# Routing in a three-part image kernel: raw centred logits on 128 partitions, tokens normalised on GpSimd

## The chip, the cores and the metric

One NeuronCore of a Trainium2 chip runs the whole program. The metric is the device time of one execution in microseconds, as the median of several executions.

## What is computed

The input is four images of 128 channels, 64 by 64. Each goes through three blocks, each with a residual connection: a contextual attention on a grouped-normalised, half-resolution image (matched patches pasted back), a self-attention of four heads over 4096 tokens behind a layer norm, and a mixture of experts. The change lies in the last one's routing, which is, cut to what matters (`x` is the layer-normalised token matrix, Bn x 4096 x 128):

```
logits = einsum('bsd,ed->bse', x, gate_w) + gate_b        # 64 experts
probs = softmax(logits, axis=1)                           # over the 4096 tokens
vals, idx = top_k(probs.transpose(0, 2, 1), 8)            # of each expert
pooled = einsum('bked,bke->bed', gathered, topv)          # weighted sum of its 8 tokens
h = gelu(concat(pooled, 1) @ weight1);  out = concat(h, 1) @ weight2
result at token s: sum over the experts that chose s of out * its weight
```

## The kernel before, in words

The program is written engine by engine in blocks, with semaphores by hand; nothing schedules it. After a setup block, a loop over four images runs four stages, each closed by a barrier of all engines (`clear_all`, L93): contextual attention, `normalize_and_project`, `self_attention`, and `route_to_experts` (L481). After the loop `experts` (L1307) runs once over all images. `X` holds the image, 128 channels by 4096 tokens; `NT` is 32 tiles of 128 tokens, `NC` 8 banks of 512 columns, `ps` all of PSUM.

`route_to_experts` before the change, engine by engine:

- TensorE turns X's 32 tiles so that tokens lie on the partitions (`ln_tensor`, L173), waits for the normalised tokens and turns them back (`ln_tensor_back`, L185), multiplies by the gate weights with the experts as 64 output partitions (L522), does the small matmul of the group statistics (L341), turns the 64 x 4096 selection in 32 pieces (L530) and sums the chosen tokens, 32 matmuls of two records each into one accumulator (pooling, L537).
- ScalarE copies the turned tokens out of PSUM (L193), takes the root of the variances (L196), copies the tokens turned back (L199), adds the gate bias (L545), takes the exponentials with their sum over 4096 columns (L547, L548), scales the selection in four quarters (L553), takes the root for the next image's normalisation (L354), copies the turned selection (L557) and makes six column-shifted copies of the half-resolution image, three of its high part and three of its low part (`shift_columns`, L378, L380).
- VectorE takes mean and variance of each token (L208, L211), a reciprocal and a Newton step, normalises 32 tiles (L219), finds the eight largest logits of each expert (L570, L572), takes the channel statistics of the next image (`channel_statistics`, L333), replaces the eight in the exponentials by zero (L577), subtracts the result from them in four quarters (L581), so that only the chosen ones are left, and prepares the next image (`group_variance`, `normalize_channels`, L363 to L369). It ends with the copy of the pooled vectors (L585).
- GpSimd clears margins (`clear_margins`, L322 to L325) and is idle after that.
- SyncE stores X to scratch, loads the next image into X once all tokens are turned (L511), and stores the selection once it is scaled (L513).

The next stage reads the half-resolution parts and their shifted copies, so that all of this must be done at the barrier.

## Time and profile before

| | us |
|---|---|
| median of 3 runs | 3394.1 (3393.44 to 3394.42) |
| the profiled execution, its own time | 3392.37 |
| its span, first to last instruction | 3390.6 |
| TensorE busy | 3044.8 (90%) |
| VectorE busy | 2604.7 (77%) |
| ScalarE busy | 2444.8 (72%) |
| GpSimd busy | 232.2 (7%) |
| mean granted clock of TensorE | 0.937 |

The profile is of one execution. PE is TensorE's matmuls and PEld its weight loads, DVE is VectorE, ACT ScalarE, POOL GpSimd and SP SyncE; Lxx is a line of the kernel. Granted clock 1.00 is 2.4 GHz and 0.50 is 1.2 GHz. The shares are averages over stages with different limits; the routing stage is some 63 us of each image's 800.

### The profile page before, as it was taken

The numbers are of one execution on the slowest core, as the hardware profiler recorded it, in microseconds if no ns is written. First come the engines' busy times: TensorE is split into PE (matmuls) and PEld (weight loads), VectorE is DVE, ScalarE is ACT, GpSimd is POOL, SyncE is SP. The second block draws the span as 40 slices with busy tenths as digits, with TensorE's granted clock in tenths as the row PEclk, the third lists the DMA queues.
The fourth block names the chain that finished last, engine by engine and source line by source line (L and its number), as shares of the span: only waits on it lengthen the run. The fifth ranks groups of instructions, "written<-read, shape, count | busy, mean of one in ns | idle before, by whom it ended". The sixth has DMA issues, their size and how long they took to land. (4 is left out here: it accounts for less than half of the span.)

```text
span 3390.6 us, 60487 instructions
## 1 busy us (share of the span) xinstructions
PE 3044.8 (90%) x25663; PEld 1388.6 (41%) x25663; DVE 2604.7 (77%) x2621; ACT 2444.8 (72%) x2990; POOL 232.2 (7%) x323
## 2 busy tenths in 40 slices
PE   5789999995978999997878999999688999999678
PEld 4643333334834333333654333333473433333345
DVE  4847998996657989988574899899675789989823
ACT  3329999994417999996534999998541999999520
POOL 1000000000000000000000000000000000000000
PEclk9899999996988999998788999999698999999779
DMA  0004565551002555553000555554100345555389
GB/s 29 0 1 107 126 129 116 123 126 63 1 0 63 116 122 126 118 127 103 14 0 13 114 128 120 121 127 104 63 1 0 85 112 127 122 121 123 85 299 361
DMA packets 66032, 325.12 MB, mean 96 GB/s; under 512 B 15488, under 2 KB 15904, under 8 KB 34512
## 3 DMA queue, kind: packets, MB, share of 16 engines
q0 software_dynamic: 36608, 251.67, 33.5%
q1 hardware_dynamic: 27984, 60.97, 5.3%
q10 hardware_dynamic: 1152, 8.39, 0.6%
q8 instruction: 211, 3.46, 0.4%
q14 instruction: 77, 0.63, 0.1%
HBM read 64.69 MB, written 21.43 MB: 25 GB/s over the span
## 5 line engine op out<-in xcount | busy, mean ns | idle before, releaser
L1256 DVE TENSOR_TENSOR S<-S,ring 128x2048 f32<-128x2048 f32 x736 | 1686.8, 2292 | 208.0 <-ACT ring L1235 157.5
L1235 ACT ACTIVATE ring<-ps 128x1536 f32<-128x1536 f32 x1024 | 1483.4, 1449 | 0.0
L1168 PE MATMUL ps<-ring,V 128*32 128x512 f32 x8192 | 1085.3, 606 | 12.4 <-DVE inverse_over_qlo L1264 12.4
L1233 ACT ACTIVATE ring<-ps 128x512 f32<-128x512 f32 x1024 | 612.3, 598 | 69.6 <-PE ps L1157 67.5
L1157 PEld LDWEIGHTS ps<-qhi,khi 32*128 32x128 f32 x4096 | 197.4, 183 | 877.0 <-ACT ring L1233 815.0
L1157 PE MATMUL ps<-qhi,khi 32*128 32x512 f32 x4096 | 522.0, 499 | 20.4 <-ACT ring L1233 12.1
L1157 PE MATMUL ps<-qlo,khi 32*128 32x512 f32 x4096 | 416.8, 394 | 0.0
L1157 PE MATMUL ps<-qhi,klo 32*128 32x512 f32 x4096 | 414.8, 393 | 0.0
L1168 PEld LDWEIGHTS ps<-ring,V 128*32 128x32 f32 x8192 | 165.8, 108 | 400.0 <-issue 360.2
L1142 POOL DMA_DIRECT2D M<-ring x192 | 161.3, 840 | 1450.9 <-ACT ring L1235 767.8
L1157 PEld LDWEIGHTS ps<-qlo,khi 32*128 32x128 f32 x4096 | 201.3, 185 | 40.0
L1157 PEld LDWEIGHTS ps<-qhi,klo 32*128 32x128 f32 x4096 | 201.1, 186 | 0.0
L832 PE MATMUL ps<-C,XT 128*128 128x512 f32 x448 | 192.9, 592 | 0.0
L776 PE MATMUL ps<-low_hi,shifted 128*128 128x256 f32 (+2 forms) x864 | 192.6, 377 | 0.0
L193 ACT ACTIVATE ring<-ps 128x512 f32<-128x512 f32 x32 | 16.1, 629 | 226.6 <-PE ps L173 226.6
L776 PEld LDWEIGHTS ps<-low_hi,shifted 128*128 128x128 f32 x864 | 152.4, 200 | 25.3
L756 DVE SCALAR_TENSOR_TENSOR X<-ps,X 128x512 f32<-128x512 f32 x32 | 22.1, 692 | 147.7 <-PE ps L832 147.7
L832 PEld LDWEIGHTS ps<-C,XT 128*128 128x128 f32 x448 | 85.1, 190 | 107.1 <-issue 105.5
L859 ACT ACTIVATE xg<-ps 128x896 f32<-128x896 f32 (+6 forms) x28 | 16.8, 599 | 134.7 <-PE ps L784 121.0
L1253 DVE TENSOR_TENSOR S<-ring 128x2048 f32<-128x2048 f32 x32 | 73.1, 2286 | 50.9 <-ACT ring L1235 50.9
L884 ACT ACTIVATE stage<-ps,mmT 128x128 f32<-128x128 f32 x256 | 69.6, 387 | 51.0 <-PE ps L794 50.8
L776 PE MATMUL ps<-low_lo,shifted 128*128 128x512 f32 (+2 forms) x432 | 94.5, 372 | 0.0
(256 smaller groups left out, 2495.5 us busy)
## 6 DMA issues: line engine op xcount, KB each, us to landing
M<-ring POOLq DMA_DIRECT2D x224, 1024.0 KB, 7.3
W<-in_L_ffn_weight_dram POOLq DMA_DIRECT2D x16, 1024.0 KB, 10.4
W<-in_L_ffn_weight_dram SPq DMA_DIRECT2D x16, 1024.0 KB, 15.8
X<-in_x_dram SPq DMA_DIRECT2D x20, 512.0 KB, 5.4
t_scratch<-X SPq DMA_DIRECT2D x4, 2048.0 KB, 7.7
inverse_over_qlo<-zi_scratch SPq DMA_DIRECT2D x112, 64.0 KB, 4.7
tin<-t_scratch SPq DMA_DIRECT2D x3, 2048.0 KB, 12.5
out_dram<-tin ACTq DMA_DIRECT2D x6, 1024.0 KB, 6.6
```

What stands on the lines that cost most here:

```text
L756: nc.vector.scalar_tensor_tensor(half, ps[:, 4 * a + 2 * i + n, :].rearrange("p (r c) -> p r c", c=LOW), 0.25, half, ALU.mult, ALU.add).th ...
L776: last = nc.tensor.matmul(ps[:, 2 * (pt % 2) + n, (lo - 4 * n) * P:BANK], shifted[wt][v][:, pt + u, :, :].rearrange("p q c -> p (q c)"), w ...
L832: last = nc.tensor.matmul(ps[:, 4 * a + 2 * i + n, :], XT[:, a, i, t, :], (C[i][:, 16 * n + 1 + a:16 * n + 17 + a, t, :] if t < LT - 1 els ...
L859: nc.scalar.activation(kept[:, at:at + n], ps[:, s:s + 2, :].rearrange("p a n -> p (a n)")[:, (l + 1) * P:LT * P], ACT.Copy).then_inc(sem( ...
L884: ins = nc.scalar.activation(stage[q % 2][:, :, lt, 1:1 + LOW], turned, ACT.Copy, scale=mmT[:, lt:lt + 1])
L1142: pool.dma_start(M[:, i % 2, :], PR[:, t % PBUFS, :], accum_op=ALU.add).then_inc(sem("tile_moved"), 16)
L1157: last = nc.tensor.matmul(ps[:, wide_bank(t) + h - 1 if h else 0, :], key[rows, kt * P:(kt + 1) * P], query[rows, block(i)], start=(k == 0 ...
L1168: last = nc.tensor.matmul(ps[h * D:(h + 1) * D, 7, :], V[:, kt, h * D:(h + 1) * D], PR[:, t % PBUFS, h * BANK:(h + 1) * BANK], start=(kt = ...
L1233: nc.scalar.activation(PR[:, t % PBUFS, 0:BANK], ps[:, 0, :], ACT.Exp, scale=SCALE1).then_inc(sem("exp_done"), 1)
L1235: nc.scalar.activation(PR[:, t % PBUFS, BANK:H * BANK], ps[:, s:s + 3, :].rearrange("p a n -> p (a n)"), ACT.Exp, scale=SCALE1).then_inc(s ...
L1253: nc.vector.tensor_tensor(dst, PR[:, first % PBUFS, :], PR[:, t % PBUFS, :], ALU.add).then_inc(sem("tile_added"), 1)
L1256: nc.vector.tensor_tensor(dst, dst, PR[:, t % PBUFS, :], ALU.add).then_inc(sem("tile_added"), 1)
```

## The change

The gate weights are centred once in the setup (each expert's mean over the 128 channels is taken off), so that the raw token times the centred gate, times the token's inverse root of variance, is the product of the normalised token and the gate. TensorE therefore multiplies each raw tile right behind its transpose, with X as the stationary operand and tokens as output partitions. VectorE scales these 32 x 64 logits per token in four operations, and TensorE turns them, two tiles side by side, to 128 partitions: expert by half of the tokens. From there on every wide step covers 2048 columns on 128 partitions instead of 4096 on 64.

The eight largest are then of a half. Their negatives are exchanged between the partitions by two small transposes; the comparison with the other half's list in rising order tells which of the eight are among the top eight of both (`mine`), and the sums of the two halves are added by a small matmul with `pairs`.

GpSimd normalises the 32 tiles that the pooling matmuls read. It also makes two of the six shifted copies (`shift_rest`); ScalarE makes four (`shift_most`). Half of the channel statistics (`channel_statistics` now takes the bank to begin with, and `part_statistics` the banks of the other half) moves behind the subtractions, the group statistics' matmul into the middle of pooling, the root behind the copies of the selection, the load of the next image behind the raw logits, and the setup loads the gate bias twice and waits for ten loads instead of nine.

```diff
+        def shift_most(act):
+
+            for k, v in ((0, 0), (0, 1), (0, 2), (1, 0)):
+                if v == 0:
+                    act.wait_ge(sem("parts_ready"), k + 1)
+                cols, into = (first.low_hi, first.low_lo)[k][:, :, v:v + LOW].bitcast(f32), first.shifted[k][v]
+                nc.scalar.activation(into[:, 0:LT], cols[:, 0:LOW].rearrange("p (q t) c -> p t q c", t=LT), ACT.Copy)
+                for r in (LT, LT + 1):
+                    ins = nc.scalar.activation(into[:, r], cols[:, r:r + LT * (ROWS - 1) + 1:LT], ACT.Copy)
+                ins.then_inc(sem("shifted_ready"), 1)
+
+        def shift_rest(pool):
+
+            pool.wait_ge(sem("parts_ready"), 2)
+            for v in (1, 2):
+                cols, into = first.low_lo[:, :, v:v + LOW].bitcast(f32), first.shifted[1][v]
+                nc.gpsimd.tensor_copy(into[:, 0:LT], cols[:, 0:LOW].rearrange("p (q t) c -> p t q c", t=LT))
+                for r in (LT, LT + 1):
+                    ins = nc.gpsimd.tensor_copy(into[:, r], cols[:, r:r + LT * (ROWS - 1) + 1:LT])
+                ins.then_inc(sem("low_shifted"), 1)
...
+                    chain(nc.vector.tensor_reduce(gmean[:], gw[:], AX.X, ALU.add))
+                    chain(nc.vector.tensor_scalar(gmean[:], gmean[:], 1.0 / P, None, ALU.mult))
+                    nc.vector.tensor_scalar(gw[:], gw[:], gmean[:], None, ALU.subtract).then_inc(sem("gate_centred"), 1)
...
+                    for h in range(2):
+                        nc.vector.tensor_tensor(pairs[:, h * E:(h + 1) * E], ident[:, 0:E], ident[:, E:P], ALU.add).then_inc(sem("ready_a"), 1)
...
-                        sp.wait_ge(sem("ln_tr"), NC)
+                        sp.wait_ge(sem("raw_logits"), 4)
...
                     @block.tensor
                     def _(pe):
-                        ln_tensor(pe)
-                        ln_tensor_back(pe, tok)
+
                         for g in range(NC):
-                            pe.wait_ge(sem("ln_out"), NC if g >= 4 else g + 1)
-                            nc.tensor.matmul(ps[0:E, g, :], wgT[:], xnT[:, g * BANK:(g + 1) * BANK],
-                                             start=True, stop=True).then_inc(sem("logits_ready"), 1)
-                        pe.wait_ge(sem("logits_out"), NC)
-                        group_statistics(pe)
-
-                        for j in range(NT):
-                            if j % 8 == 0:
-                                pe.wait_ge(sem("scaled"), j // 8 + 1)
-                            last = nc.tensor.transpose(ps[:, j // 8, (j % 8) * E:(j % 8 + 1) * E], rest[:, j * P:(j + 1) * P], ident[0:E, 0:E])
-                            if j % 8 == 7:
+                            if g >= 4:
+                                pe.wait_ge(sem("ln_raw"), g - 3)
+                            for r in range(4):
+                                j = 4 * g + r
+                                last = nc.tensor.transpose(ps[:, g % 4, r * P:(r + 1) * P], X[:, j * P:(j + 1) * P], ident[:])
+                            last.then_inc(sem("ln_tr"), 1)
+                            for r in range(4):
+                                j = 4 * g + r
+                                last = nc.tensor.matmul(ps[:, 4 + j // 8, (j % 8) * E:(j % 8 + 1) * E], X[:, j * P:(j + 1) * P], wgT[:],
+                                                        start=True, stop=True)
+                            if g % 2:
+                                last.then_inc(sem("raw_logits"), 1)
+
+                        for k in range(HT):
+                            if k % 8 == 0:
+                                pe.wait_ge(sem("tokens_scaled"), 2 + k // 8 * 2)
+                            last = nc.tensor.transpose(ps[:, k // 4, (k % 4) * P:(k % 4 + 1) * P], scaledT[:, k].rearrange("p h e -> p (h e)"), ident[:])
+                            if k % 4 == 3:
+                                last.then_inc(sem("logits_ready"), 1)
+
+                        pe.wait_ge(sem("top_ready"), 1)
+                        nc.tensor.transpose(ps[0:8, 4, 0:P], low[:], ident[:]).then_inc(sem("best_turned"), 1)
+                        pe.wait_ge(sem("best_swapped"), 2)
+                        nc.tensor.transpose(ps[:, 5, 0:8], swapped[:], ident[0:8, 0:8]).then_inc(sem("best_back"), 1)
+                        pe.wait_ge(sem("probs_ready"), 1)
+                        nc.tensor.matmul(ps[:, 6, 0:1], pairs[:], zsum[:], start=True, stop=True).then_inc(sem("sums_paired"), 1)
+
+                        for k in range(HT):
+                            if k % 4 == 0:
+                                pe.wait_ge(sem("scaled"), k // 4 + 1)
+                            last = nc.tensor.transpose(ps[:, k // 4, (k % 4) * P:(k % 4 + 1) * P], rest[:, k * P:(k + 1) * P], ident[:])
+                            if k % 4 == 3:
                                 last.then_inc(sem("turned_sel"), 1)
 
-                        for j in range(NT):
-                            if j % 8 == 0:
-                                pe.wait_ge(sem("kept_sel"), j // 8 + 1)
-                            last = nc.tensor.matmul(ps[:, 4, 0:E], tok[:, j, :], selT[:, j, :], start=(j == 0), stop=(j == NT - 1))
+                        for k in range(HT):
+                            if k % 4 == 0:
+                                pe.wait_ge(sem("kept_sel"), k // 4 + 1)
+                            pe.wait_ge(sem("tokens_normed"), HT + k + 1)
+                            for h in range(2):
+                                last = nc.tensor.matmul(ps[:, 4, 0:E], tok[:, HT * h + k, :], selT[:, k, h, :],
+                                                        start=(k == 0 and h == 0), stop=(k == HT - 1 and h == 1))
+                            if k == 3:
+                                group_statistics(pe)
                         last.then_inc(sem("pooled_done"), 1)
 
                     @block.scalar
                     def _(act):
-                        ln_scalar(act, tok, w[:], y[:], xnT)
                         for g in range(NC):
-                            act.wait_ge(sem("logits_ready"), g + 1)
-                            nc.scalar.activation(logit[:, g * BANK:(g + 1) * BANK], ps[0:E, g, :], ACT.Identity, bias=bg[:]).then_inc(sem("logits_out"), 1)
-                        act.wait_ge(sem("top_ready"), 1)
+                            act.wait_ge(sem("ln_tr"), g + 1)
+                            nc.scalar.activation(tok[:, 4 * g:4 * g + 4, :], ps[:, g % 4, :].rearrange("p (r n) -> p r n", n=P),
+                                                 ACT.Copy).then_inc(sem("ln_raw"), 1)
+                        act.wait_ge(sem("ln_var"), 1)
+                        nc.scalar.activation(y[:], w[:], ACT.Sqrt).then_inc(sem("ln_root"), 1)
+                        for k in range(4):
+                            act.wait_ge(sem("logits_ready"), k + 1)
+                            nc.scalar.activation(logit[:, k * BANK:(k + 1) * BANK], ps[:, k, :], ACT.Identity, bias=bg[:]).then_inc(sem("logits_out"), 1)
+                        act.wait_ge(sem("spread_ready"), 1)
                         nc.scalar.activation(topp[:], top[:], ACT.Exp, bias=nmax[:])
                         nc.scalar.activation(prob[:], logit[:], ACT.Exp, bias=nmax[:], accum_out=zsum[:]).then_inc(sem("probs_ready"), 1)
 
                         for k in range(4):
                             act.wait_ge(sem("selected"), k + 2)
...
-                        group_root(act)
                         for k in range(4):
                             act.wait_ge(sem("turned_sel"), k + 1)
-                            nc.scalar.activation(selT[:, 8 * k:8 * k + 8, :], ps[:, k, :].rearrange("p (r n) -> p r n", n=E), ACT.Copy).then_inc(sem("kept_sel"), 1)
-                        shift_columns(act)
+                            nc.scalar.activation(selT[:, 4 * k:4 * k + 4].rearrange("p r h e -> p r (h e)"),
+                                                 ps[:, k, :].rearrange("p (r n) -> p r n", n=P), ACT.Copy).then_inc(sem("kept_sel"), 1)
+                        group_root(act)
+                        shift_most(act)
 
                     @block.gpsimd
                     def _(pool):
                         clear_margins(pool)
+                        pool.wait_ge(sem("tokens_scaled"), 1)
+                        for k in range(HT):
+                            for h in range(2):
+                                j = HT * h + k
+                                nc.gpsimd.tensor_scalar(tok[:, j, :], tok[:, j, :], mv[:, j, 0:1], y[:, j:j + 1],
+                                                        ALU.subtract, ALU.mult).then_inc(sem("tokens_normed"), 1)
+                        shift_rest(pool)
 
                     @block.vector
                     def _(dve):
                         chain = chain_of(dve, sem("chain_dve"))
-                        ln_vector(dve, chain, tok, st, mv, w, y, t)
                         for g in range(NC):
-                            dve.wait_ge(sem("logits_out"), g + 1)
-                            last = nc.vector.max(out=best[:, g, :], in_=logit[:, g * BANK:(g + 1) * BANK])
+                            dve.wait_ge(sem("ln_raw"), g + 1)
+                            for r in range(4):
+                                last = nc.vector.bn_stats(st[:, 4 * g + r, :], tok[:, 4 * g + r, :])
+                        chain(last)
+                        for j in range(NT):
+                            last = nc.vector.bn_aggr(mv[:, j, :], st[:, j, :])
+                        chain(last)
+                        nc.vector.tensor_scalar(w[:], mv[:, :, 1], LN_EPS, None, ALU.add).then_inc(sem("ln_var"), 1)
+                        dve.wait_ge(sem("ln_root"), 1)
+                        chain(nc.vector.reciprocal(y[:], y[:]))
+                        newton_rsqrt(dve, chain, y[:], w[:], t[:])
+                        for c in (0, 2, 1, 3):
+                            dve.wait_ge(sem("raw_logits"), c + 1)
+                            each = y[:, 8 * c:8 * c + 8].rearrange("p (j o) -> p j o", o=1).broadcast_to([P, 8, E])
+                            nc.vector.tensor_tensor(scaledT[:, c % 2 * 8:c % 2 * 8 + 8, c // 2, :], ps[:, 4 + c, :].rearrange("p (j e) -> p j e", e=E),
+                                                    each, ALU.mult).then_inc(sem("tokens_scaled"), 1)
+                        for k in range(4):
+                            dve.wait_ge(sem("logits_out"), k + 1)
+                            last = nc.vector.max(out=best[:, k, :], in_=logit[:, k * BANK:(k + 1) * BANK])
                         chain(last)
                         chain(nc.vector.max(out=top[:], in_=best[:].rearrange("e g k -> e (g k)")))
-                        nc.vector.tensor_scalar(nmax[:], top[:, 0:1], -1.0, None, ALU.mult).then_inc(sem("top_ready"), 1)
-                        channel_statistics(dve, chain)
+
+                        nc.vector.tensor_scalar(low[:], top[:], -1.0, None, ALU.mult).then_inc(sem("top_ready"), 1)
+                        dve.wait_ge(sem("best_turned"), 1)
+                        for h in range(2):
+                            nc.vector.tensor_copy(swapped[:, h * E:(h + 1) * E], ps[0:8, 4, (1 - h) * E:(2 - h) * E]).then_inc(sem("best_swapped"), 1)
+                        dve.wait_ge(sem("best_back"), 1)
+                        nc.vector.tensor_tensor(nmax[:], ps[:, 5, 0:1], low[:, 0:1], ALU.min).then_inc(sem("spread_ready"), 1)
+
+
+                        chain(nc.vector.tensor_copy(other[:], ps[:, 5, 0:8]))
+                        chain(nc.vector.max(out=rising[:], in_=other[:]))
+                        nc.vector.tensor_tensor(mine[0:E], rising[0:E], low[0:E], ALU.is_ge)
+                        chain(nc.vector.tensor_tensor(mine[E:P], rising[E:P], low[E:P], ALU.is_gt))
+                        chain(part_statistics(dve, range(NC // 2)))
                         dve.wait_ge(sem("probs_ready"), 1)
+                        chain(nc.vector.tensor_tensor(topp[:], topp[:], mine[:], ALU.mult))
 
                         chain(nc.vector.match_replace(out=rest[:], in_to_replace=topp[:], in_values=prob[:], imm_value=0.0))
-                        nc.vector.reciprocal(rz[:], zsum[:]).then_inc(sem("selected"), 1)
+                        dve.wait_ge(sem("sums_paired"), 1)
+                        nc.vector.reciprocal(rz[:], ps[:, 6, 0:1]).then_inc(sem("selected"), 1)
                         for k in range(4):
-                            quarter = rest[:, k * QT:(k + 1) * QT]
-                            nc.vector.tensor_tensor(quarter, prob[:, k * QT:(k + 1) * QT], quarter, ALU.subtract).then_inc(sem("selected"), 1)
+                            quarter = rest[:, k * BANK:(k + 1) * BANK]
+                            nc.vector.tensor_tensor(quarter, prob[:, k * BANK:(k + 1) * BANK], quarter, ALU.subtract).then_inc(sem("selected"), 1)
+                        channel_statistics(dve, chain, NC // 2)
                         group_variance(dve, chain)
                         normalize_channels(dve, chain)
                         dve.wait_ge(sem("pooled_done"), 1)
```

Where the order of the instructions on TensorE changes, the whole routing stage before (`rest` is the selection, `selT` the turned one, `ge` the channel statistics):

```order
L173 MATMUL ps<-ident,X 128x128 x32
L185 MATMUL ps<-ident,tok 128x128 x32
L522 MATMUL ps<-xnT,wgT 64x512 x8
L341 MATMUL ps<-ge,gmat 128x2
L530 MATMUL ps<-ident,rest 128x64 x32
L537 MATMUL ps<-selT,tok 128x64 x32
```

and with the change, from its last group of transposes on (seven pairs of the first two rows stand ahead of them):

```order
L567 MATMUL ps<-ident,X 128x128 x4
L571 MATMUL ps<-wgT,X 128x64 x4
L579 MATMUL ps<-ident,scaledT 128x128 x16
L584 MATMUL ps<-ident,low_top 8x128
L586 MATMUL ps<-ident,swapped 128x8
L588 MATMUL ps<-zsum,pairs 128x1
L593 MATMUL ps<-ident,rest 128x128 x16
L602 MATMUL ps<-selT,tok 128x64 x8
L346 MATMUL ps<-ge,gmat 128x2
L602 MATMUL ps<-selT,tok 128x64 x24
```

The gate's product has moved into the first transposes and taken pooling's shape, the transposes back are gone, and the group statistics stand behind a quarter of pooling.

On GpSimd the stage before is the four clears:

```order
L322 MEMSET xg 128x64
L323 MEMSET low_hi 128x1156
L324 MEMSET low_lo 128x1156
L325 MEMSET sq 128x1156
```

and with the change, behind the same four:

```order
L641 TENSOR_SCALAR tok<-tok,mv,y 128x128 [waits tokens_scaled]
L641 TENSOR_SCALAR tok<-tok,mv,y 128x128 x31
L404 CAST shifted<-low_lo 128x1024 [waits parts_ready]
L406 CAST shifted<-low_lo 128x128 x2
L404 CAST shifted<-low_lo 128x1024
L406 CAST shifted<-low_lo 128x128 x2
```

The shifted copies are queued behind all 32 tiles.

## Rows read from the trace of the kernel before

**Rows 1.** The page: costliest groups, busy and mean ns; issues, KB and us to landing.

```profile
L756 DVE SCALAR_TENSOR_TENSOR X<-ps,X 128x512 f32<-128x512 f32 x32 | 22.1, 692 | 147.7 <-PE ps L832 147.7
...
X<-in_x_dram SPq DMA_DIRECT2D x20, 512.0 KB, 5.4
```

**Rows 2.** Order of time, image 0's routing stage: start us, busy us, engine, line, operation.

```profile
778.12 6.24 PE L173 MATMUL ps<-ident,X 128*128 128x128 f32 x32 [1.84 <-PEq L96]
...
779.24 0.60 ACT L193 ACTIVATE tok<-ps 128x512 f32<-128x512 f32 x1 [15.52 <-PE ps L173]
779.87 6.68 DVE L208 BATCH_NORM_STATS2 st<-tok 128x6 f32<-128x128 f32 x32 [3.07 <-ACT tok L193]
...
787.03 1.94 SPq L319 DMA_DIRECT2D X<-in_x_dram  x4
...
790.61 8.30 DVE L219 TENSOR_SCALAR tok<-tok,mv,y 128x128 f32<-128x128 f32 x32
...
807.38 0.69 DVE L570 MAX8 best<-logit 64x8 f32<-64x512 f32 x1 [0.17 <-ACT logit L545]
...
808.35 0.14 DVE L573 TENSOR_SCALAR nmax<-top 64x1 f32<-64x1 f32 x1
808.42 4.82 DVE L333 BATCH_NORM_STATS2 gst<-X 128x6 f32<-128x512 f32 x8
...
808.86 3.69 ACT L548 ACTIVATE prob<-logit,nmax 64x4096 f32<-64x4096 f32 x1
...
814.08 4.40 DVE L577 MATCH_REPLACE8 rest<-topp,prob 64x4096 f32<-64x4096 f32 x1
...
814.24 0.56 PE L341 MATMUL ps<-ge,gmat 128*128 128x2 f32 x2 [7.62 <-DVE ge L337]
...
818.60 4.60 DVE L581 TENSOR_TENSOR rest<-prob,rest 64x1024 f32<-64x1024 f32 x4
819.83 4.55 ACT L553 ACTIVATE rest<-rest,rzg 64x1024 f32<-64x1024 f32 x4 [7.18 <-DVE rest L581]
...
826.44 13.91 PE L537 MATMUL ps<-selT,tok 128*128 128x64 f32 x64 [0.88 <-ACT selT L557]
...
826.90 2.41 DVE L363 TENSOR_SCALAR xg<-X,gmv,gsm 128x4096 f32<-128x4096 f32 x1
...
830.08 1.07 ACT L378 ACTIVATE shifted<-low_hi 128x1024 fp32r<-128x1024 f32 x1 [2.23 <-DVE low_hi L366]
...
831.46 1.07 ACT L378 ACTIVATE shifted<-low_hi 128x1024 fp32r<-128x1024 f32 x1
...
840.48 0.27 DVE L585 COPY poolT<-ps 128x64 f32 x1 [8.17 <-PE ps L537]
```

**Rows 3.** Busy by stretches with the granted clock; the last row is the order of time.

```profile
core 0: us, PE busy (x) PEld busy (x) DVE busy (x) ACT busy (x) POOL busy (x), PEclk, DMA share, GB/s
214.20:217.90 3.70, 3.65 (x32) 3.48 (x32) 2.35 (x13) 2.98 (x7) 0.00 (x0) 1.00 0.02 4
778.10:783.40 5.30, 5.28 (x25) 5.30 (x26) 3.53 (x17) 3.00 (x5) 3.13 (x4) 0.50 0.82 345
783.40:784.50 1.10, 0.96 (x9) 0.72 (x7) 1.10 (x6) 0.99 (x3) 0.00 (x0) 1.00 0.62 253
826.40:840.40 14.00, 13.91 (x64) 13.72 (x64) 5.77 (x7) 9.76 (x21) 0.00 (x0) 0.50 0.28 57
...
246.08 7.31 PE L260 MATMUL ps<-wv,ring 128*128 128x128 f32 x64
```

**Rows 4.** Groups of instructions on POOL, whole program: busy and mean ns of one.

```profile
L323 POOL MEMSET low_hi<- 128x1156 f32 x5 | 5.4, 1077 | 0.0
...
L417 POOL TENSOR_SCALAR_AFFINE_SELECT gmat<-gmat 128x128 f32<-128x128 f32 x1 | 0.5, 530 | 0.1
...
L411 POOL TENSOR_SCALAR_AFFINE_SELECT ident<-ident 128x128 f32<-128x128 f32 x1 | 0.3, 287 | 0.2 <-POOL ident L410 0.2
...
L410 POOL MEMSET ident<- 128x128 f32 x1 | 0.2, 204 | 0.3 <-POOLq L1495 0.3
```

More of the change, by code:

```diff
@@ L325, in clear_margins, with part_statistics, channel_statistics @@
             nc.gpsimd.memset(first.sq[:], 0.0).then_inc(sem("margins"), 1)
-        def channel_statistics(dve, chain):
-            gst, gmv, ge2 = first.gst, first.gmv, first.ge2
-            for k in range(NC):
+        def part_statistics(dve, chunks):
+            for k in chunks:
                 if k % (NC // LOADS) == 0:
                     dve.wait_ge(sem(f"x_in{k * LOADS // NC}"), 16)
-                last = nc.vector.bn_stats(gst[:, k, :], X[:, k * BANK:(k + 1) * BANK])
-            chain(last)
+                last = nc.vector.bn_stats(first.gst[:, k, :], X[:, k * BANK:(k + 1) * BANK])
+            return last
+        def channel_statistics(dve, chain, begin=0):
+            gmv, ge2, gst = first.gmv, first.ge2, first.gst
+            chain(part_statistics(dve, range(begin, NC)))
             chain(nc.vector.bn_aggr(gmv[:], gst[:]))
@@ L452, in _ @@
                     chain = chain_of(dve, sem("chain_dve"))
-                    dve.wait_ge(sem("load"), 9 * 16)
+                    dve.wait_ge(sem("load"), 10 * 16)
                     w3 = wqkv[:].rearrange("p (n k) -> p n k", k=3)
```

50 lines of the change are left out of this document (31 added, 19 removed).

## The prediction

> **What bounds the kernel now.** I read the page first, then the order of time of one routing stage, then the clock by stretches. The first group shows two rows of the page, a line of VectorE's and one of the transfers [rows 1]; a stage that is taken once per image is small beside attention's groups, so shares of the span don't help here. The routing stage has to be read in order of time [rows 2]. Image 0's begins with TensorE's first transpose at 778.12 us and ends with the copy of the pooled vectors at 840.48 + 0.27 = 840.75. That is 62.6 us, four times in the program; below, "+" times count from 778.12. Nothing of the neighbouring stages overlaps it, since a barrier stands on both sides.
>
> In those rows the reader is to see one relay. The transposes take 6.24 us and VectorE's statistics follow at 6.68 / 32 = 0.21 us a tile. The inverse roots are ready when the normalising begins, at 790.61 (+12.5). VectorE normalises for 8.30 us, and the tokens are turned back and multiplied by the gate beside and after it; the top eight are known at 808.49 (+30.4). The exponential takes 3.69 us but VectorE fills that time with channel statistics, the replacement starts at 814.08 (+36.0), and four subtractions run at 4.60 / 4 = 1.15. Scaling ends at 824.38 (+46.3) and pooling runs from 826.44 to 840.35 (+48.3 to +62.2). VectorE and ScalarE are done with the next image's preparation by about +60, so TensorE's pooling sets the end.
>
> TensorE's price depends on its clock [rows 3]. All of pooling ran at a granted 0.50 (1.2 GHz) although TensorE was busy 13.91 of 14.00 us. The transposes at the stage's start stood at 0.50 for 5.3 us, then at 1.00. Prices at 1.00 come from attention's preparation.
>
> **The change, part by part,** in the order of time.
>
> 1. TensorE's front now holds 32 transposes and 32 matmuls with X as stationary and 64 columns moving. That is pooling's own shape, 13.91 / 32 = 0.435 us each at 0.50 [rows 2]. ScalarE's copies follow groups of four transposes at 0.85 us a group (5.3 us for 25 transposes at 0.50 is 0.21 each [rows 3]). A group of both is 0.85 + 1.74 = 2.59 us. The eighth group of transposes starts at 7 x 2.59 = +18.1. The first group's copy began 1.12 us after the stage did and the statistics 0.63 later [rows 2], so the last four tiles' statistics run +19.9 to +20.7. From the end of the statistics (786.55) to the roots (790.61) went 4.06 us: **roots at +24.8 instead of +12.5**, 12.3 lost. The clock is the choice here; I take 0.50 throughout, because the 0.50 stretch of pooling shows that this shape doesn't raise it, and two thirds of the front's time is this shape.
>
> 2. Removed behind that: VectorE's 8.30 us, 32 transposes back, eight copies and eight wide matmuls. Added: four multiplications from PSUM of 128x512, nearest row 0.69 us [rows 1], some 0.65 apart, to +27.5. TensorE starts after two of them (+26.2); four groups at 0.85 pace ScalarE's copy (0.60) and VectorE's maxima (0.69) [rows 2]; the last maximum ends at +31.3, the eight are merged by +31.7. The halves are then exchanged: a transpose, two PSUM copies, a transpose, a minimum. None is in the trace; small VectorE operations take 0.14 [rows 2], and TensorE's small one 0.56. Bounds: 0.14 x 3 + 2 x 0.3 = 1.0 and 0.14 x 3 + 2 x 0.56 + four hand-overs of 0.25 = 2.5; I take 1.55. **The shift is known at +33.2 instead of +30.4**: of the 12.3 lost, 9.5 are back.
>
> 3. On 128 partitions the wide steps halve. The exponential: 3.69 becomes about 1.9 (with what precedes it, done by +35.7). VectorE has only half of the channel statistics left as cover (4.82 / 2 = 2.4) but four small operations more (0.8), and is ready at +36.7, 1 us behind ScalarE. Replacement 4.40 / 2 + 0.15, the reciprocal 0.15, four subtractions at 0.62 (half of 1.15 and a fixed part): +41.6. Scaling's last quarter ends at +42.3 **instead of +46.3**.
>
> 4. TensorE turns 16 tiles for 32; the last four after the last quarter, to +43.2. ScalarE's order has changed too: the selection is copied before the root, so pooling no longer waits for the root's table load. **Pooling starts at +43.2 instead of +48.3.** It keeps its 13.91 us and has the group statistics' 0.56 in its middle: end +57.7, with VectorE's copy +58.0.
>
> 5. Beside pooling: the other half of the channel statistics (2.4) now stands behind the subtractions. TensorE reaches the group statistics after eight matmuls, at +46.7, when VectorE's part (+45.0) is done. Variance, root and Newton step as before, the normalised image from +49.3 (2.41), high part, squares and low part as before, complete at +54.7. ScalarE shifts four of six copies, 1.38 apart [rows 2], from +52.5: +58.0.
>
> 6. POOL has two new duties [rows 4]. It normalises 32 tiles of 128x128, beginning at +25.5; the matmul of pair k waits for 17 + k of them. No such operation is in the trace; the nearest rows of that size are a memset (0.20) and a select (0.29 to 0.53). I take 0.40: done at +38.3, before pooling begins. Then it makes the last two shifted copies, queued behind the tiles and behind VectorE's low part. Bounds for one set (1024 and twice 128 columns): by the memset 1.0 + 0.4 = 1.4; by the select's 0.53 / 0.20 over the memset 3.7. I take 2.1, the ratio 0.29 / 0.20 of the plain one, so +54.8 + 4.1 = **+58.9, and that is the new end of the stage**: 3.7 us less than 62.6.
>
> 7. SyncE starts the next image's load when the raw logits are done (+20.9, was +8.9). Four transfers of 512 KB, issued within 1.94 us, 5.4 us to landing each: in by +28.2, wanted at about +34 [rows 1, 2]. The selection's store becomes two and ends well before pooling. Nothing.
>
> 8. The setup, once: one DMA issue more (SyncE's four issues take 1.94 / 4 = 0.49 each [rows 2]) ahead of what everything waits for, three gate operations of 0.15 to 0.3 and two additions, all on VectorE's chain: +1.7.
>
> Sum: 4 x (-3.7) + 1.7 = -13.1 on the profiled execution's own 3392.4, which lies 1.7 below the median of the runs shown (3394.1): **3379 us**. A measurement of this kernel can tell 0.2% (6.8 us) from no change.
>
> **The rivals.**
> - *The clock rises in the front.* For: transposes alone raised it after 5.3 us, and a quarter to a third of the front is transposes [rows 3]. Against: pooling's 14 us at 0.50. At 1.00 a transpose is 3.65 / 32 = 0.114 and a matmul, in two records, 2 x 7.31 / 64 = 0.228. A group then takes 1.37; two groups at 0.50 and six at 1.00 make 13.4 instead of 20.7 us, and everything behind moves with it, POOL too (done at +31). 4 x 7.3 = 29 us: 3350. The Trainium skill, TensorE: Matmul & The Clock Gate, Part 1, says that activity releases the throttle and advises keeping the engine continuously busy; by that rule this front, which never pauses, is the rival's case. The fully busy pooling at 0.50 speaks against reading it so simply. Chance 0.16.
> - *The tail eats it.* If a set of shifted copies costs POOL its upper bound of 3.7, the stage ends at +62.2; 4 x (-0.4) + 1.7: 3392, no change. For: nothing but ScalarE's 1.38 for the same set, a faster engine at this. Chance 0.12.
> - *Slower: POOL's normalising becomes the bound.* Two scalars per partition and a semaphore with each tile could make 1.2 us of one. Then the tiles end at +25.5 + 38.4 = +63.9, and the two sets of copies, queued behind them, at +68.0: 5.4 us later than now, 4 x 5.4 + 1.7 = 23, 3415. It decides from about 1.0 us a tile, five times the memset and twice the slowest select. The Trainium skill, GPSIMD Engine Reference, section 4.1, gives elementwise work to VectorE, and section 8 warns of contention with VectorE's two-input operations; its ratio of 1.96 on VectorE's 0.26 a tile would be an estimate of 0.51 us, still hidden. Chance 0.07.
>
> **How the numbers follow.** Forecast 0.62, the clock 0.16, the tail 0.12, slower 0.07, which leaves 0.03 for what I haven't seen. The predicted time is the forecast's. Its own bounds (exchange 1.0 to 2.5, copies 1.4 to 3.7 with ScalarE's +58.0 as the floor, setup) are 3374 to 3388. The range reaches down past the clock's case and up to just short of the tail's: 3347 to 3391, leaving out about 0.17. Faster by over 0.2% (below 3387.3): nearly all of the forecast and the clock, 0.77. Within: the tail and a rest, 0.14. Slower: 0.09.
>
> **What would show it.** Right: the granted clock at 0.50 through 20.7 us of front; roots near +24.8; POOL's tiles done by +40; pooling from +43; the last instruction before the barrier POOL's copy near +59. Wrong: 1.00 in the front; waits of the pooling matmuls on POOL's tiles; a wait of VectorE for the exchange of well over 2 us; POOL's copies far from 2 us a set.

## The result and the profile after

The changed kernel took **3364.4 us** (median of 4 runs, 3360.0 to 3368.5), the kernel before, run beside it, 3393.8 (3392.4 to 3394.4): a ratio of 0.9912, interval 0.990 to 0.9924, 29.4 us faster. The forecast was 3379, 14.8 faster: the direction was right, the size half of what came. The profiled execution took 3364.6 us with a span of 3362.8.

The stage of image 1 starts at 1575.43. Below, "+" times count from a stage's first transpose, and a stage ends where POOL's memset of `stage` opens the next one; before, that stood at +64.3 in image 0 and at +64.1 in images 1 and 2 (image 3 has none). The first view is the order of time (start us, busy us, engine, line, operation, names, count, idle time before and its releaser), in answer to [rows 2].

```profile
1575.43 1.08 PE L567 MATMUL ps<-ident,X 128*128 128x128 f32 x4 [1.88 <-PEq L96]
...
1576.31 1.81 PE L571 MATMUL ps<-wgT,X 128*128 128x64 f32 x8
...
1577.91 1.06 PE L567 MATMUL ps<-ident,X 128*128 128x128 f32 x4
...
1583.67 1.19 PE L571 MATMUL ps<-wgT,X 128*128 128x64 f32 x8
...
1585.98 0.61 PE L567 MATMUL ps<-ident,X 128*128 128x128 f32 x4
...
1587.26 0.61 PE L567 MATMUL ps<-ident,X 128*128 128x128 f32 x4
...
1594.73 2.48 DVE L663 TENSOR_TENSOR scaledT<-ps,y 128x512 f32<-128x512 f32 x4
1595.53 30.59 POOL L641 TENSOR_SCALAR tok<-tok,mv,y 128x128 f32<-128x128 f32 x32 [16.98 <-DVE scaledT L663]
...
1601.46 0.17 DVE L671 TENSOR_SCALAR low_top<-top 128x8 f32<-128x8 f32 x1
...
1602.80 0.16 DVE L676 TENSOR_TENSOR nmax<-ps,low_top 128x1 f32<-128x1 f32 x1 [0.37 <-PE ps L586]
...
1606.67 2.27 DVE L687 MATCH_REPLACE8 rest<-topp,prob 128x2048 f32<-128x2048 f32 x1
...
1614.03 2.25 PE L602 MATMUL ps<-selT,tok 128*128 128x64 f32 x16
...
1618.60 2.47 DVE L368 TENSOR_SCALAR xg<-X,gmv,gsm 128x4096 f32<-128x4096 f32 x1
...
1624.63 2.63 PEld L602 LDWEIGHTS ps<-selT,tok 128*128 128x128 f32 x12 [2.57 <-POOL tok L641]
...
1626.08 1.06 POOL L404 CAST shifted<-low_lo 128x1024 fp32r<-128x1024 f32 x1
1627.10 0.52 POOL L406 CAST shifted<-low_lo 128x128 fp32r<-128x128 f32 x2
...
1627.58 0.27 DVE L697 COPY poolT<-ps 128x64 f32 x1 [3.51 <-PE ps L602]
...
1630.75 1.94 POOL L781 MEMSET stage<- 128x1088 f32 x2 [1.67 <-issue]
```

Three things are to be seen. The front's groups of transposes start at 1575.43 and 1577.91 (2.45 apart over the first four), and later at 1585.98 and 1587.26 (1.28 apart): the time of a group halves on the way. POOL's 32 tiles fill 30.59 us, from +20.1 to +50.7, and its shifted copies stand directly behind them, with no idle time in brackets. And the pooling matmuls end in waits for those tiles. The stage ends at +55.3.

The clock by stretches answers to [rows 3]; the first four rows are image 0's stage from its start at 780.63, the others image 1's.

```profile
core 0: us, PE busy (x) PEld busy (x) DVE busy (x) ACT busy (x) POOL busy (x), PEclk, DMA share, GB/s
780.60:799.00 18.40, 18.37 (x91) 18.40 (x91) 6.11 (x28) 4.26 (x8) 3.14 (x4) 0.50 0.28 115
...
802.40:809.20 6.80, 3.40 (x16) 3.27 (x16) 5.41 (x17) 2.14 (x4) 3.94 (x6) 0.50 0.72 258
812.70:822.90 10.20, 3.47 (x16) 3.38 (x17) 10.01 (x19) 5.79 (x10) 10.20 (x12) 0.50 0.00 0
822.90:829.70 6.80, 5.76 (x50) 5.48 (x48) 5.36 (x15) 2.58 (x5) 6.80 (x8) 1.00 0.66 157
...
1575.40:1584.00 8.60, 8.57 (x43) 8.60 (x43) 2.62 (x12) 1.88 (x4) 3.15 (x4) 0.50 0.59 246
1584.00:1594.30 10.30, 5.99 (x55) 5.85 (x55) 7.50 (x57) 4.41 (x7) 0.00 (x0) 1.00 0.29 97
1594.30:1614.70 20.40, 9.05 (x40) 8.18 (x41) 17.90 (x38) 10.94 (x16) 19.17 (x24) 0.50 0.21 67
1614.70:1621.60 6.90, 5.61 (x50) 5.50 (x50) 4.90 (x12) 1.65 (x3) 6.90 (x7) 0.99 0.47 116
```

The same front ran at 0.50 (1.2 GHz) for 18.4 us in image 0 and for 8.6 us in image 1; images 2 and 3 are like image 1. The pooling, all at 0.50 before, now runs at 1.00 from its start in image 0 and from 0.7 us behind it in image 1, for some 7 us, and ends at 0.50. What the clock made of the stage (us after the stage's first transpose; image 0's tiles and copies are in the rows below, the rest from the order of time):

| | before | after, image 0 | after, images 1 to 3 |
|---|---|---|---|
| roots ready | 12.4 to 12.5 | 23.8 | 19.2 to 19.3 |
| replacement starts | 35.9 to 36.0 | 35.5 | 31.1 to 31.2 |
| pooling | 48.2 to 62.2 | 42.6 to 57.0 | 38.5 to 52.0 |
| last of POOL's tiles | - | 55.5 | 50.5 to 50.7 |
| POOL's last shifted copy | - | 58.5 | 53.4 to 53.7 |
| next stage opens (not in image 3) | 64.1 to 64.3 | 60.2 | 55.1 to 55.3 |

```profile
805.26 30.87 POOL L641 TENSOR_SCALAR tok<-tok,mv,y 128x128 f32<-128x128 f32 x32 [21.52 <-DVE scaledT L663]
836.09 1.05 POOL L404 CAST shifted<-low_lo 128x1024 fp32r<-128x1024 f32 x1
...
838.56 0.53 POOL L406 CAST shifted<-low_lo 128x128 fp32r<-128x128 f32 x2
840.81 1.95 POOL L781 MEMSET stage<- 128x1088 f32 x2 [1.72 <-issue]
```

So a stage saves 4.1 us in image 0, 8.8 in image 1 and 9.0 in image 2; with image 3, whose copies end like image 2's, taken as 9.0, that is 30.9 in all. The setup costs 1.44 (the opening memset at 49.07, was 47.63). What is left over to the span's difference of 27.8 lies where nothing was changed: 1.1 us lost on the way to the first stage and 3.4 behind the last, 2.8 won between the stages. Stretches at 0.50 lie on other work there; that they are the cause is not shown.

Finally POOL's groups and one line's account (minimum, median, maximum ns; who waited), in answer to [rows 4]:

```profile
L641 POOL TENSOR_SCALAR tok<-tok,mv,y 128x128 f32<-128x128 f32 x128 | 122.5, 968 | 72.3 <-DVE scaledT L663 72.3
...
L404 POOL CAST shifted<-low_lo 128x1024 fp32r<-128x1024 f32 x8 | 8.4, 1046 | 0.0
...
L406 POOL CAST shifted<-low_lo 128x128 fp32r<-128x128 f32 x16 | 4.2, 285 | 0.0
```

```profile
L641 POOL TENSOR_SCALAR tok<-tok,mv,y x128: 782/788/3367, 805.3 to 3202.3; 128x128 f32<-128x128 f32 x128
...
who waited for it (us, times):
  PE ps L602: 14.7, 8
  PEld ps L602: 8.8, 5
```

A tile's median is 0.788 us and its mean 0.968. In image 1, 27 of 32 take 0.78 to 0.80; the long ones lie where VectorE runs its wide operations from SBUF:

```profile
1618.49 6.08 POOL L641 TENSOR_SCALAR tok<-tok,mv,y 128x128 f32<-128x128 f32 x2
1618.60 2.47 DVE L368 TENSOR_SCALAR xg<-X,gmv,gsm 128x4096 f32<-128x4096 f32 x1
1621.11 0.69 DVE L371 CAST low_hi<-xg 128x1024 fp32r<-128x1024 f32 x1
```

Two tiles there take 6.08 us: one lasts as long as the normalised image is written, the next through the high part, the squares and the low part. The Trainium skill, SBUF — State Buffer, section "SBUF: two separate sides", says that VectorE (in an operation with two SBUF inputs or in a two-port mode) and GpSimd share a pair of ports, that whichever of the two starts first holds it for the whole instruction, and that the other waits. The trace agrees that one of them waits, but not on which: the GpSimd tile's record starts at 1618.49, 0.11 us ahead of VectorE's operation, and GpSimd was still the one held up, while VectorE's 2.47 us is 2.41 when POOL is idle.

### The profile page after: what moved, and what is told of

Its sections match the earlier page's. It is cut to its first block and busy times, and to the rows that moved or that the text cites. A ratio compares the mean times of both kernels' runs of the same rounds, so it can differ in the third digit from the quotient of the medians.

```text
span 3362.8 us, 60670 instructions
## 1 busy us (share of the span) xinstructions
PE 3020.6 (90%) x25743; PEld 1394.4 (41%) x25743; DVE 2564.2 (76%) x2530; ACT 2390.9 (71%) x2918; POOL 366.7 (11%) x475
## 5 line engine op out<-in xcount | busy, mean ns | idle before, releaser
L1269 PE MATMUL ps<-qhi,khi 32*128 32x512 f32 x4096 | 522.0, 499 | 20.6 <-ACT ring L1345 12.1
L641 POOL TENSOR_SCALAR tok<-tok,mv,y 128x128 f32<-128x128 f32 x128 | 122.5, 968 | 72.3 <-DVE scaledT L663 72.3
L1365 DVE TENSOR_TENSOR S<-ring 128x2048 f32<-128x2048 f32 x32 | 73.1, 2285 | 51.5 <-ACT ring L1347 51.5
## 6 DMA issues: line engine op xcount, KB each, us to landing
tin<-t_scratch SPq DMA_DIRECT2D x3, 2048.0 KB, 13.3
```

What stands on the lines that cost most here:

```text
L641: nc.gpsimd.tensor_scalar(tok[:, j, :], tok[:, j, :], mv[:, j, 0:1], y[:, j:j + 1], ALU.subtract, ALU.mult).then_inc(sem("tokens_normed"), 1)
L1269: last = nc.tensor.matmul(ps[:, wide_bank(t) + h - 1 if h else 0, :], key[rows, kt * P:(kt + 1) * P], query[rows, block(i)], start=(k == 0 ...
L1365: nc.vector.tensor_tensor(dst, PR[:, first % PBUFS, :], PR[:, t % PBUFS, :], ALU.add).then_inc(sem("tile_added"), 1)
```

## The experiments

**Theory 1**, after the result: the stage's end is POOL's chain (roots, 32 tiles at 0.97, two sets of copies at 1.5), and its start hangs on the front's clock. **The rival**: the new route of the logits sets the time and GpSimd's tiles are cover. Each kernel was timed beside the kernel before on one chip; the first four shared one (before 3393.1), the next four another (3393.1), the last had a third (3393.9). Differences between experiments on different chips, and to the changed kernel's 3364.4, are therefore good to a few us only.

### e1: the tiles left out

GpSimd's wait and loop (L637 to L642) and this wait of TensorE are gone, so that pooling sums raw tokens, neither centred nor scaled:

```
-                            pe.wait_ge(sem("tokens_normed"), HT + k + 1)
```

> The changed kernel without GpSimd's normalising: the pooling matmuls read raw tokens, so the kernel leaves out centring and scaling of the pooled tokens. Theory 1, GpSimd's 32 tiles (0.775 us each, more where VectorE blocks them) and the two shifted copies behind them end the stage: they end at 839.1 in image 0, while ScalarE's copies end at 836.6 already. Then each stage shortens by 2.5 us only and the next chain (subtractions, channel statistics, root, normalised image, shifted copies) takes over: about 3364 - 10 = 3354. No tensor-engine wait for tokens is left. Theory 2, the tiles are not what ends the stage (pooling itself or the preparation is): within 3 us of 3364.

**3355.5 us** (3355.0 to 3356.8; 0.9888, 0.9871 to 0.9904). The stages of images 0 and 1 end at +53.2 and +53.1, image 3's copies come as early, and image 2's stage, whose front stayed at 0.50 for 18.4 us, ends at +56.9. In the three with an early clock, pooling takes 7.9 us, from +38.2 to +46.1, and ScalarE's copies are last, at +51.5. So POOL's chain held the stage by 2.1 us with an early clock and 3.3 with a late one: the bound it took over, but with ScalarE and VectorE close behind.

### e2: the tiles on VectorE

```
+                        for j in range(NT):
+                            last = nc.vector.tensor_scalar(tok[:, j, :], tok[:, j, :], mv[:, j, 0:1], y[:, j:j + 1],
+                                                           ALU.subtract, ALU.mult)
+                        last.then_inc(sem("tokens_normed"), 1)
                         for k in range(4):
                             dve.wait_ge(sem("logits_out"), k + 1)
```

GpSimd's loop is gone, and pooling waits for the one signal.

> The changed kernel with the 32 tiles normalised on VectorE again (0.26 us each), right behind the scaled logits; GpSimd keeps only the two shifted copies. Theory 1: the relay through VectorE grows by 8.3 us, GpSimd's chain vanishes, so a stage ends 8.3 - 2.5 = 5.8 us later: 3364 + 23 = 3387, most of the change's gain gone. Theory 2 (the gain comes from the 128 partitions and the raw logits, GpSimd's part is worth little): 3364 to 3370.

**3381.0 us** (3380.0 to 3382.6; 0.9964, 0.9950 to 0.9978), with an early clock in all four fronts: roots +19.1, pooling +44.8 to +52.7, the stage's end +59.7, 4.5 behind the changed kernel's with an early clock. Here the tiles stand on the path of the maxima:

```profile
1597.57 8.29 DVE L661 TENSOR_SCALAR tok<-tok,mv,y 128x128 f32<-128x128 f32 x32
...
1605.76 2.48 DVE L666 MAX8 best<-logit 128x8 f32<-128x512 f32 x4
```

Of the 29.4 us, the move to GpSimd is worth 16.6 (3381.0 less 3364.4) although a tile costs POOL three times VectorE's 0.26. The rest of the change, raw logits and 128 partitions together, stands in e2 at 12.1 (3393.1 less 3381.0). The rival falls as far as the tiles go: they were cover and bound at once.

### e3: raw logits from 128 columns

The gate's matrix stands twice in `wgT`, and each of the front's matmuls but every eighth moves 128 columns, the later 64 of which the next one overwrites.

```
-                                last = nc.tensor.matmul(ps[:, 4 + j // 8, (j % 8) * E:(j % 8 + 1) * E], X[:, j * P:(j + 1) * P], wgT[:],
+                                wide = 1 if j % 8 == 7 else 2
+                                last = nc.tensor.matmul(ps[:, 4 + j // 8, (j % 8) * E:(j % 8 + wide) * E], X[:, j * P:(j + 1) * P], wgT[:, 0:wide * E],
```

> The raw-logit matmuls stream 128 columns (the gate weights twice, the second half of the result is overwritten by the next matmul) where they streamed 64; the stationary load of the same size stays. Theory A, the granted clock in the front follows what TensorE streams: it rises in image 0 too, about 5 us after the front's start as with the transposes alone in the kernel before, and stays at 1.00 to its end; roots at +17 to +18 in all images (now +23.8 in image 0, +19.3 in the others), each microsecond of it worth one at the stage's end: 6 + 3 x 1.5 = 10 us, 3354. Theory B, it depends on when the stage starts alone: image 0 stays at 0.50 through the front, and the time is 3364 within 4.

**3357.1 us** (3354.6 to 3358.3; 0.989, 0.9874 to 0.9907). In all four fronts the clock was up after 5.1 to 5.2 us:

```profile
1569.20:1574.40 5.20, 5.13 (x25) 5.16 (x26) 1.69 (x8) 1.20 (x2) 3.15 (x4) 0.50 0.83 347
1574.40:1584.70 10.30, 7.98 (x73) 7.84 (x72) 6.87 (x49) 4.87 (x7) 0.00 (x0) 1.00 0.15 54
```

Roots +17.8, tiles +18.6 to +49.5, the end +54.1 to +54.2: the tiles and the end moved with the roots, as theory 1 has it. Pooling did not profit: from +36.7 to +50.9 it ran at a granted 0.50 in all four images, as before the change, and the tiles and copies, last at +52.5, still covered it. An early clock in the front is thus no sign of the clock in pooling.

### e4: the tiles split between GpSimd and ScalarE

```
+                        nc.vector.scalar_tensor_tensor(shift[:], mv[:, :, 0], -1.0, y[:], ALU.mult, ALU.mult).then_inc(sem("shift_ready"), 1)
...
+                            nc.scalar.activation(tok[:, j, :], tok[:, j, :], ACT.Identity, bias=shift[:, j:j + 1],
+                                                 scale=y[:, j:j + 1]).then_inc(sem("act_normed"), 1)
```

GpSimd takes 14 tiles, ScalarE 6 after the roots and 12 behind the exponential, where it waits for VectorE; pooling waits once, for all.

> Nothing left out: the tiles are shared, GpSimd normalises 14, ScalarE 18 (0.3 us each as Identity with scale and bias, 6 while it waits for the turned logits, 12 behind the exponential; one more small VectorE operation makes the bias). Theory 1: GpSimd's tiles end 11 us after they begin, the stage ends with the preparation as without the tiles: 2.5 us less per image, 3354, unless ScalarE's 12 tiles (3.6 us) push the scaling of the selection, at most 1 us. Theory 2: no change, 3364 within 3.

**3359.8 us** (3354.7 to 3368.2; 0.9901, 0.9881 to 0.9922): not to be told from the changed kernel. The trace shows both halves of why. GpSimd is done at +30.9, and with an early clock the stage ends at +53.2 to +53.3, 2 us better. Image 1's front was late (0.50 for 18.3 us), its pooling ran at 0.50 from +43.1 to +57.3, and the end was +59.3. (In e1 a front as late was followed by pooling at 1.00, in 7.5 us.)

### e5: the transposes ahead of the matmuls

One line is added, so that the front is 32 transposes and then 32 matmuls:

```
                             last.then_inc(sem("ln_tr"), 1)
+                        for g in range(NC):
                             for r in range(4):
```

> The changed kernel with all 32 transposes ahead of all 32 raw-logit matmuls (nothing else): statistics and roots are ready at +12.5 as in the kernel before, the matmuls run beside them. Theory A (once up, the clock stays up through matmuls of this shape, as behind the rise in the interleaved fronts): it rises about 5 us after the start, raw logits done near +13.5, GpSimd's tiles from +13.5 to +44, its shifted copies to +47, and the preparation ends there too; 3364 - 3 x 6.4 - 11.4 = 3333. Theory B (this shape alone lets it fall, as pooling stood at 0.50): raw logits done near +19.5, the last scaled logits with them, the preparation ends at +51.7 as in images 1 to 3 now: 3352.

**3340.2 us** (3337.7 to 3341.8; 0.984, 0.9825 to 0.9855), 24 better than the changed kernel. The statistics no longer wait for matmuls between the transposes: roots at +12.4, where they were before the change. The clock was up at +4.9 to +5.1 in every image, and stayed up through the 32 matmuls:

```profile
1564.30:1569.30 5.00, 4.92 (x24) 4.95 (x25) 3.17 (x16) 2.78 (x5) 3.15 (x4) 0.51 0.87 364
1569.30:1577.60 8.30, 8.22 (x75) 8.08 (x73) 7.76 (x58) 3.30 (x6) 0.01 (x1) 1.00 0.09 37
```

The tiles still bound the stage: +13.2 to +44.0, the end at +48.6 to +48.7. Theory A's marks came, but its 3333 was missed by 7: the rest of an image took 736.4 to 736.6 us, where it took 733.3 to 734.6 in the changed kernel.

### e6: the normalised image on ScalarE

A test of the long tiles: `xg` is written by ScalarE (scale and bias), with VectorE waiting for it.

```
+            nc.scalar.activation(first.xg[:, 1:IMG + 1, :], X[:].rearrange("p (r c) -> p r c", c=IMG), ACT.Identity,
+                                 bias=first.gsm[:, 2:3], scale=first.gsm[:, 0:1]).then_inc(sem("xg_ready"), 1)
```

> The changed kernel with the next image's normalisation (4096 columns, 2.41 us on VectorE) made by ScalarE in the routing stage, one small VectorE operation more for its bias. Blocking theory (a GpSimd tile waits while VectorE runs an operation with two SBUF inputs or that fast one-input form, and else takes 0.78): the two tiles of 2.7 to 3.4 us that lie beside it vanish, unless a cast or a two-input operation meets a tile; the 32 tiles take about 26.5 us instead of 30.5. Rival (tiles at the end of the queue are slow for a reason of their own, the pooling matmuls' reads of the same tiles among them): long tiles stay at the same places in the queue.

One run: 3366.4 us. The 32 tiles take 26.1 us for 30.6, and the two long ones of 2.7 and 3.4 us are gone:

```profile
L651 POOL TENSOR_SCALAR tok<-tok,mv,y x128: 782/788/1911, 799.8 to 3197.4; 128x128 f32<-128x128 f32 x128
```

What stays is 1.91, where VectorE makes its four subtractions of `rest` (L702 there), each with two SBUF inputs. That supports the mechanism: a POOL tile lasts as long as VectorE's operations of that kind beside it. The high part, the squares and the low part moved behind the tiles too (1615.14 in image 1, with the tiles done at 1614.31), so the run doesn't say what each of them costs a tile. The time didn't gain, since ScalarE needs 3.80 us for what takes VectorE 2.41 and the copies then stood at +53.3.

### e7, e8 and e9: the edits together

e7 is the split of e4 and the width of e3, with pooling at 128 columns too (both halves' products, of which the wanted quarters are added at the end); e8 adds the order of e5; e9 is e4 and e5 alone, without any width. Beside the diffs above, the wide pooling is

```
-                                last = nc.tensor.matmul(ps[:, 4, 0:E], tok[:, HT * h + k, :], selT[:, k, h, :],
-                                                        start=(k == 0 and h == 0), stop=(k == HT - 1 and h == 1))
+                                last = nc.tensor.matmul(ps[:, 4 + h, 0:2 * E], tok[:, HT * h + k, :], selT[:, k].rearrange("p h e -> p (h e)"),
+                                                        start=(k == 0), stop=(k == HT - 1))
```

> Three edits together, nothing left out: tiles shared by GpSimd (14) and ScalarE (18), raw-logit matmuls 128 columns wide, and pooling 128 columns wide too (both halves' weights streamed, the half that is wanted kept of each). Theory 1 with the clock following what is streamed: roots at +17.8 in every image, GpSimd's tiles done by +30, pooling at 1.00 from +37 to +45, ScalarE's shifted copies end the stage at +50.2 in all four images (now +58.5 once, +53.6 thrice), 64.1 - 52 = 12.1 less per image than before: 3393 - 48 + 1 = 3346, with a spread between runs of 3 us or less, as no start finds a slow front. Theory B of the wide run would show slow pooling: 0.50 and end at +51 to +52, no better than 3352.

> The one before plus transposes ahead of matmuls. If the clock stays up: raw logits done near +13.5, everything behind the front 4.5 us earlier than there, stage end at +45.7: 3346 - 18 = 3328. If the wide matmuls let it fall: within 3 us of the one before.

> The changed kernel with two edits together: the 32 transposes of the front ahead of all 32 raw-logit matmuls, and the tokens split between GpSimd (14 tiles) and ScalarE (18). The matmuls keep their 64 columns; the kernel that had these two edits and all moving operands at 128 columns took 3330.3 us. Theory A (width only matters by the clock: a matmul of 64 columns takes as long as one of 128, and with the transposes in front the clock is already up after about 5 us, so width has nothing left to give; pooling into one bank saves the extra copy and sum of some 0.3 us an image): 3329 us, within 3 us of 3330.3, roots at +12.4 us. Theory B (the wide matmuls keep the clock up behind the front too, and that is worth something): the shared memory of the front's clock is lost in the second half of the stage, pooling goes from 7.9 to over 12 us in each image, 3340 us or more.

**e7: 3354.6 us** (3352.3 to 3356.7 in three runs, with a fourth of 5478.5 left out; 0.9878, 0.986 to 0.9896), a miss of 9. Its stages end at +52.3 to +52.5, 1.7 us ahead of e3's and with 2.5 us between the medians to show for it, from two chips (0.7 between the profiled spans). The rest of an image takes 736.2 us where it took 734.4 in e3 and 733.3 in the changed kernel. More work at 0.50 can be seen there, which fits and is not shown to be all of it. The stretch that begins some 93 us behind the routing stage lasts 20.5 us instead of 17.1, and one of 3.5 us stands in the next image's preparation, which ran at 1.00 in the changed kernel. The first two rows are e7, the last two the changed kernel, from the same places:

```profile
1713.60:1734.10 20.50, 7.43 (x15) 3.96 (x16) 18.58 (x23) 10.16 (x21) 1.89 (x2) 0.50 0.00 0
1792.10:1795.60 3.50, 3.50 (x17) 3.50 (x18) 1.81 (x9) 1.79 (x3) 0.00 (x0) 0.51 0.01 2
```

```profile
1724.00:1741.10 17.10, 4.99 (x12) 3.06 (x13) 15.19 (x20) 6.79 (x15) 1.89 (x2) 0.50 0.00 0
1801.70:1805.20 3.50, 2.25 (x21) 2.01 (x19) 3.50 (x19) 3.48 (x8) 0.00 (x0) 1.00 0.01 2
```

**e8: 3330.3 us** (3327.3 to 3331.3; 0.981, 0.9797 to 0.9824), as expected: roots +12.5, pooling +31.2 to +39.2, the end +46.1. **e9: 3325.6 us** (3324.8 to 3330.0; 0.9796, 0.9782 to 0.9809), the best of all, 68 us below the kernel before and 39 below the changed one. Its stage is e8's to within 0.1 us at every mark but the pooled copy (0.3 earlier), and the profiled spans are 3328.3 and 3328.5, so that the 4.7 us between the medians, from two chips and with intervals of the ratio that overlap, are not laid to the edit. Theory B of e9 falls: pooling kept its 7.9 us at 64 columns. Of the front's matmuls the two kernels have the same row, e8's first:

```profile
L577 PE MATMUL ps<-wgT,X 128*128 128x128 f32 (+1 forms) x256 | 29.0, 274 | 0.0
```

```profile
L574 PE MATMUL ps<-wgT,X 128*128 128x64 f32 x256 | 29.0, 274 | 0.0
```

Not tried: the layout on 128 partitions or the raw logits undone by themselves, and a VectorE two-input operation moved off POOL's tiles on its own.

## Why the prediction was right and wrong

- **Step 1, the front at 0.50 throughout, is the step that failed.** It held in image 0: the roots came at +23.8, forecast +24.8 (a group of 2.45 for 2.59), and that stage saved 4.1 us against 3.7. In the other three the clock rose at +8.4 to +8.6, the roots came at +19.2 to +19.3 and a stage saved 8.8 to 9.0: it ends 4.9 to 5.1 us before image 0's, and three times that is the 15 that were missing. The argument was that pooling at 0.50 for 13.9 us shows that this shape doesn't raise the clock, and two thirds of the front is that shape; but the other third is transposes, which stood ahead of a rise in [rows 3], and the step gave that no weight. The runs contradict the argument in another way too: in e5 32 matmuls of this shape in a row kept 1.00, and in e1 nearly all of pooling ran at it, in e3 none. The clock of a stretch did not follow from its matmuls' shape alone. The rival named the event, with a rise after 5.3 us and 7.3 us an image; it came later and brought 4.6 at the roots. One kernel has both kinds of front, and a late one costs some 4.9 us at the stage's end. Its four runs spread over 8.6 us; that this is the fronts is not shown, as the kernel before spread over 2.0 in four runs but over 7.1 to 9.8 in the eight or nine beside the experiments.
- **Step 6, the tile at 0.40 us, was half of what came.** The tile took 0.79 us undisturbed and 0.97 in the mean. The last tile came at +55.5 in image 0, forecast +38.3. The slower rival said that this decides from about 1.0 us, and its mechanism (tiles, then copies queued behind) is what the stage did; with 0.97 it cost 2.1 to 3.3 us a stage (e1) and not a loss. The estimate of 0.51 by the ratio in the Trainium skill, GPSIMD Engine Reference, was closer than 0.40 and still low, and the warning of contention in its section 8 held. The two sets of copies took 1.5 each, forecast 2.1 within 1.4 to 3.7. So the forecast +58.9 for POOL's last copy and the measured +58.5 of image 0 agree by two errors: tiles 17 us late, and the rest early.
- **Step 2**: the exchange took 1.34 + 0.16 = 1.5 us in image 1 (1601.46 to 1602.96) and 1.4 in image 0, forecast 1.55. **Step 3**: the replacement at +35.5 in image 0, forecast +36.7, with 2.27 us for 2.35. **Step 4**: pooling from +42.6, forecast +43.2. That it keeps 13.91 us at 0.50 was near in the time and wrong in its reason: its matmuls ran partly at 1.00 and then waited for tiles, and it lasted 13.3 to 14.4. In e1 it lasts 7.5 to 7.9.
- **Step 5**: the normalised image at +47.0 in image 0, forecast +49.3, because pooling began 0.6 earlier and the matmuls ahead of the group statistics ran at 1.00 (1.90 us for 3.48). **Step 7**: the load cost nothing. **Step 8**: 1.44, forecast 1.7.
- **The tail's rival** fell with the price of the copies. That the rest of the image is unchanged was taken for granted, and holds to within 3 us an image only: the stretches at 0.50 move.

## What to carry to other kernels

Work that goes to a slower engine under cover should be priced by that engine's own row for that operation, and else by both ends of the sum: here the tile was twice its forecast and took the cover away, and the remedy was to share it with a second engine that had gaps (nothing to be seen in e4 alone, 14.6 us from e5 to e9, on two chips). When two streams of TensorE work feed different engines, issue first the one whose consumers have the longer chain: one line moved the roots by 7 us an image and was worth nearly as much as the whole change. Where the granted clock can rise in a stretch, work out both cases and let the range show it: the same front was early in one image and late in the next of one execution.

## What the runs showed of the hardware

- With transposes and 64-column matmuls alternating, the clock of the front rose after 8.2 to 8.6 us in most images, and after 15.8 or 18.3 to 18.4 in one image each of four of the five profiled executions; with 128-column matmuls, or with the transposes first, 4.7 to 5.2 in every one. Why an alternating front is sometimes late, with nothing different in the program, stays open.
- An f32 matmul with 128 stationary columns took the same time with 64 and with 128 moving ones (0.227 us in two records at 1.00, e8 and e9): the added columns were free.
- A GpSimd tensor_scalar of 128x128 f32 with two scalars per partition takes 0.78 to 0.79 us, and up to 3.37 us when VectorE's wide operations from SBUF run beside it. VectorE itself lost 0.06 us of 2.41.
- ScalarE normalises such a tile in 0.39 to 0.40 us (4.71 us for 12 and 2.42 for 6 in e9).
